# Keys of layer 1 sent through the block exchange of the probabilities instead of a TensorE transpose

**Profiler page.** How to read it: one execution, slowest core, us unless ns; L and a number is a source line. 1 busy time by engine, 2 the same in 40 slices (tenths; PEclk the granted TensorE clock), 3 DMA queues, 4 the chain that set the end, 5 groups by cost and what they waited for, 6 DMA issues and landing times.

```text
span 1394.4 us, 25996 instructions
## 1 busy us (share of the span) xinstructions
PE 1363.4 (98%) x7826; PEld 1194.3 (86%) x7826; DVE 1040.3 (75%) x1888; ACT 843.8 (61%) x2886; POOL 603.6 (43%) x947
## 2 busy tenths in 40 slices
PE   8999999999999999999999999999999999998987
PEld 7888888888888887878888888888888888887885
DVE  6777777777777778778777776786877868778876
ACT  5545454555555555577676676776766767667443
POOL 2313131313232237565454444554534445458854
PEclk9999999999999999999999999999999999999999
DMA  7343434343434353567677667766677666677001
GB/s 249 92 114 92 114 90 113 91 114 92 114 91 114 90 144 106 144 179 198 190 205 193 185 194 201 208 181 172 199 204 205 190 189 196 192 198 219 1 23 38
DMA packets 162807, 206.55 MB, mean 148 GB/s; under 512 B 18336, under 2 KB 115104, under 8 KB 162336
## 3 DMA queue, kind: packets, MB, share of 16 engines
q1 hardware_dynamic: 162720, 205.63, 52.6%
HBM read 129.53 MB, written 76.02 MB: 147 GB/s over the span
## 4 chain that ended last, share of the span: by engine, by line
PE 83%; DVE 6%; POOL 4%; issue 3%; ACT 2%; DMA 1%; SPq 0%; POOLq 0%; ACTq 0%
PE ps L615 22%; PE ps L540 18%; PE ps L518 12%; PE ps L501 11%; PE ps L600 9%; PE ps L574 6%; PE ps L567 3%; POOL pr L1442 1%; PE ps L569 1%; ACT pr L862 1%; DVE junk L1130 1%; ACT pr L938 1%; DVE PL L1070 1%; POOL hs L1473 1%; DMA PT<-turned_p 1%
## 5 line engine op out<-in xcount | busy, mean ns | idle before, releaser
L1440 POOL TENSOR_TENSOR pr<-pr,rsum 128x128 f32<-128x128 f32 (+1 forms) x128 | 66.0, 515 | 660.8 <-DVE rsum L1171 660.8
L862 ACT ACTIVATE pr<-ps,nbias,qsc 128x256 f32<-128x256 f32 x256 | 141.4, 562 | 105.8 <-DVE nbias L1293 104.2
L615 PE MATMUL ps<-woH,OH 128*128 128x512 f32 x512 | 201.1, 393 | 2.8 <-DVE OL L1070 2.2
L615 PE MATMUL ps<-woL,OH 128*128 128x512 f32 x512 | 200.0, 391 | 0.0
L615 PE MATMUL ps<-woH,OL 128*128 128x512 f32 x512 | 199.2, 389 | 0.0
L783 ACT ACTIVATE OH<-ps 128x512 fp32r<-128x512 f32 x128 | 76.7, 600 | 159.7 <-PE ps L600 159.7
L1442 POOL TENSOR_SCALAR pr<-pr,rsum 128x128 f32<-128x128 f32 (+1 forms) x384 | 171.7, 463 | 0.0
L1200 DVE STREAM_TRANSPOSE pT<-pr 128x512 f32<-128x512 f32 (+1 forms) x125 | 121.4, 971 | 48.3 <-POOL pr L1442 48.3
L540 PE MATMUL ps<-wkH,xH 128*128 128x256 f32 x512 | 149.8, 293 | 0.7 <-DVE VL L1070 0.7
L540 PE MATMUL ps<-wkH,xL 128*128 128x256 f32 x512 | 144.6, 282 | 0.0
L540 PE MATMUL ps<-wkL,xH 128*128 128x256 f32 x512 | 144.5, 282 | 0.0
(11 more groups left out here) (166 smaller groups left out, 4185.2 us busy)
## 6 DMA issues: line engine op xcount, KB each, us to landing
turned_p<-pT SPq DMA_DIRECT2D x244, 128.0 KB, 2.4
PT<-turned_p SPq DMA_DIRECT2D x61, 512.0 KB, 3.6
turned_qk<-qkT SPq DMA_DIRECT2D x256, 96.0 KB, 2.1
QKt<-turned_qk SPq DMA_DIRECT2D x64, 384.0 KB, 3.8
rawq<-in_wq SPq DMA_DIRECT2D x64, 256.0 KB, 3.3
rawko<-in_wo SPq DMA_DIRECT2D x64, 256.0 KB, 4.2
turned_p<-pT SPq DMA_DIRECT2D x256, 64.0 KB, 1.8
PT<-turned_p SPq DMA_DIRECT2D x64, 256.0 KB, 2.7
```

The costliest lines, as they stand in the source:

```text
L615: mm = pe.matmul(ps[:, B_Y, :], l, r, start=n == 0 and i == 0, stop=n == HPG - 1 and i == 2)
L862: x = act.activation(pr[:, h, :].rearrange("p (j k r) -> p k j r", j=2, k=4), keys, ACT.Exp, bias=nbias[:, h:h + 1], scale=qsc[:, b % 2, h ...
```

**Timings so far.**

| | before |
|---|---|
| median of 3 runs (lowest, highest) | 1396.82 us (1396.65, 1397.5) |
| profiled execution: time, span | 1396.23 us, 1394.4 us |
| TensorE busy, mean granted clock | 98% of the span, 0.997 |
| VectorE, ScalarE, GpSimd busy | 75%, 61%, 43% |
| TensorE's share of the chain that ended last | 83% |
| layer 1: write of turned probabilities, 4 x 64 KB | 1.8 us from issue to landing |
| layer 1: read back, 256 KB | 2.7 us from issue to landing |

**Task.**

```python
qkv = hidden_states @ w_qkv
q = qkv[..., :NH * D].reshape(B, S, NKV, G, D)
k = qkv[..., NH * D:NH * D + NKV * D].reshape(B, S, NKV, D)
v = qkv[..., NH * D + NKV * D:].reshape(B, S, NKV, D)
scores = jnp.einsum('bqhgd,bkhd->bhgqk', q, k) * scale
...
attn = jax.nn.softmax(scores + bias[None], axis=-1)
out = jnp.einsum('bhgqk,bkhd->bqhgd', attn, v).reshape(B, S, NH * D)
return out @ w_o
```

**Change tried.** TensorE transposes only the first two key tiles of layer 1. The others are turned in blocks by VectorE as a fifth tile beside the four of the probabilities, written and read back with them, and split from there: the high part by ScalarE behind the queries, the low part by VectorE behind the block transposes. So keys and values are projected three steps ahead instead of two, with a buffer of eight value tiles, and the special order near the end (`LAST_KV`, `kv_two`) is gone. VectorE's split of the next group's key and value weights moves from the end of b = 5 to behind the maximum of b = 5, ScalarE's from b = 5 to b = 4.

```diff
+TILES = (HPG + 1, HPG * 2)
...
+        def turned_k():
+            return PT[:, 0:TILES[0] * S].rearrange("p (q h c) -> p h q c", q=4, c=32)[:, HPG]
+        def key_by_pe(s):
+            return isinstance(s, int) and 0 <= s < 2
...
             def fetch_p(a, s):
-                n = HPG * (a + 1) * S
+                n = TILES[a] * S
                 need(sp, dve_p[a], (a + 1) * s)
+                if a == 0 and not (isinstance(s, int) and s == 0):
+                    sp.wait_ge(dve_k[0], min(s + 2, STEPS) if isinstance(s, int) else s + 2)
...
TensorE, first():
-                if early_kv:
+                if kv_early(g, b):
                     project_kv(0, g, b, 2)
...
-                if live(g, b, 1):
+                if live(g, b, 1) and key_by_pe(s + 1):
                     turn_keys(g, b)
-                if kv_one(g, b) and not early_kv:
-                    project_kv(0, g, b, 2)
+                if kv_one(g, b):
+                    project_kv(0, g, b, 3)
...
ScalarE, first(), behind the high queries:
+                if live(g, b, 1):
+                    need(act, sc_done[0], s)
+                    if key_by_pe(s + 1):
+                        act.wait_ge(kt_done, s + 2)
+                        high(KHL[:, (b + 1) % 2, 0, 0:S], ps[:, B_T, 0:S]).then_inc(act_k[0], 1)
+                    else:
+                        act.wait_ge(p_in[0], 16 * s)
+                        high(KHL[:, (b + 1) % 2, 0, 0:S].rearrange("p (q c) -> p q c", q=4), turned_k()).then_inc(act_k[0], 1)
...
-                if b == 5 and live(g, b, 0) and not last:
-                    split_wkv(g + 1)
+                if b == 4 and live(g, b, 0):
                     split_wkv(g + 1)
...
VectorE, turn_blocks_p():
+                x = dve.transpose(out[:, :, 0:HPG], pr[:, :, 0:S].rearrange("p h (k r) -> p k h r", r=32))
+                if live(g, b, 2):
+                    dve.wait_ge(act_kv[0], s + 3)
+                    x = dve.transpose(out[:, :, HPG:HPG + 1], kraw[:, b % 2, 0:1].rearrange("p j (k r) -> p k j r", r=32))
+                x.then_inc(dve_tp[0], 1)
...
VectorE, first():
-                if peeled(g) and s == LAST_KV + 1:
+                if b == 5 and live(g, b, 0):
                     split_wkv(g + 1)
...
-                if live(g, b, 1):
-                    dve.wait_ge(act_k[0], s + 2)
-                    low(KHL[:, (b + 1) % 2, 1, 0:S], ps[:, B_T, 0:S], KHL[:, (b + 1) % 2, 0, 0:S]).then_inc(dve_k[0], 1)
...
                 if live(g, b, 0):
                     turn_blocks_p(0, g, b)
+                if live(g, b, 1):
+                    dve.wait_ge(act_k[0], s + 2)
+                    keys = [KHL[:, (b + 1) % 2, i, 0:S] for i in range(2)]
+                    if key_by_pe(s + 1):
+                        low(keys[1], ps[:, B_T, 0:S], keys[0]).then_inc(dve_k[0], 1)
+                    else:
+                        high, lows_ = (k.rearrange("p (q c) -> p q c", q=4) for k in keys)
+                        low(lows_, turned_k(), high).then_inc(dve_k[0], 1)
...
-                if b == 5 and live(g, b, 0) and not (peeled(g) and s == LAST_KV + 1):
-                    split_wkv(g + 1)
```

More of the change, by code:

```diff
@@ L56 @@
 TAIL = STEPS - 3
-LAST_KV = STEPS - 4
 O_ORDER = (2, 3, 0, 1)
@@ L116, in build @@
         ps = top.enter_context(nc.psum_tensor("ps", [P, 8, 512], F32))
-        dP = [nc.dram_tensor(f"turned_p{a}", (2, 4, 32, 4, HPG * (a + 1) * 32), F32, kind="Internal").ap() for a in range(2)]
+        dP = [nc.dram_tensor(f"turned_p{a}", (2, 4, 32, 4, TILES[a] * 32), F32, kind="Internal").ap() for a in range(2)]
         dQK = nc.dram_tensor("turned_qk", (2, 4, 32, 4, (HPG + 2) * 32), F32, kind="Internal").ap()
@@ L140, in build @@
         VL = alloc(attn, "VL", [P, 4, 2, HD], F32R)
-        values = [(VH, VL), tuple(v[:, 0].rearrange("p h n -> p (h n)").rearrange("p (v j d) -> p v j d", v=B, j=2) for v in (QH, QL))]
+        values = [tuple(v.rearrange("p v j d -> p (v j) d").unsqueeze(2) for v in (VH, VL)), tuple(v[:, 0].rearrange("p h n -> p (h n)").rearrange("p (v j d) -> p v j d", v=B, j=2) for v in (QH, QL))]
         rawq = alloc(attn, "rawq", [P, HPG, NC, HD])
@@ L284, in turned_p @@
         def turned_p(a, j):
-            return PT[:, 0:HPG * (a + 1) * S].rearrange("p (q h j c) -> p j h q c", q=4, h=HPG, c=32)[:, j]
+            if a == 0:
+                return PT[:, 0:TILES[0] * S].rearrange("p (q h c) -> p h q c", q=4, c=32)[:, 0:HPG]
+            return PT[:, 0:TILES[1] * S].rearrange("p (q h j c) -> p j h q c", q=4, h=HPG, c=32)[:, j]
+        def turned_k():
+            return PT[:, 0:TILES[0] * S].rearrange("p (q h c) -> p h q c", q=4, c=32)[:, HPG]
+        def key_by_pe(s):
+            return isinstance(s, int) and 0 <= s < 2
         def by_q(v):
@@ L301, in values_of, with kv_early @@
         def values_of(a, s, b):
-            if a == 0 and isinstance(s, int) and s == STEPS - 1:
-                return [v[:, B - 1, 0:1] for v in values[1]]
-            return [v[:, b % (4 if a == 0 else B), 0:a + 1] for v in values[a]]
+            return [v[:, b % B, 0:a + 1] for v in values[a]]
         def kv_one(g, b):
-            return live(g, b, 2) and not (peeled(g) and B * g + b == LAST_KV + 1)
-        def kv_two(g, b):
-            return peeled(g) and B * g + b == LAST_KV
+            return live(g, b, 3) and not (peeled(g) and B * g + b < -1)
+        def kv_early(g, b):
+            return peeled(g) and -2 <= B * g + b < 0
         def q_slot(v, b):
@@ L700, in first @@
                 s = B * g + b
-                early_kv = peeled(g) and s == -2
                 if live(g, b, 0):
                     scores(0, g, b)
-                if early_kv:
+                if kv_early(g, b):
                     project_kv(0, g, b, 2)
@@ L718, in first @@
                     project_out(0, g, b)
-                if kv_two(g, b):
-                    project_kv(0, g, b, 3)
             def second(g, b):
@@ L892, in high_new_values @@
                     act.wait_ge(sc_done[0], STEPS - 4)
-                    act.wait_ge(kt_done, STEPS - 1)
+                    act.wait_ge(dve_tp[0], STEPS - 3)
                 if a == 1 and isinstance(s, int) and s == 1:
-                    act.wait_ge(kt_done, STEPS)
+                    act.wait_ge(dve_tp[0], STEPS - 2)
                 kv = ps[:, B_P1, 0:(a + 1) * 2 * HD].rearrange("p (j n) -> p j n", n=2 * HD)
                 par = b % 2
-                if a == 0 and isinstance(s, int) and s == STEPS - 1:
-                    act.wait_ge(sc_done[0], STEPS - 4)
                 high(values_of(a, s, b)[0], kv[:, :, HD:2 * HD])
@@ L940, in first @@
                     x.then_inc(act_exp[0], 1)
-                if live(g, b, 1):
-                    act.wait_ge(kt_done, s + 2)
-                    need(act, sc_done[0], s)
-                    high(KHL[:, (b + 1) % 2, 0, 0:S], ps[:, B_T, 0:S]).then_inc(act_k[0], 1)
+                if kv_early(g, b):
+                    high_new_values(0, s + 2, b + 2)
                 if q_live(0, g, b):
@@ L948, in first @@
                     high(QH[:, half, m], ps[:, q_bank(g, b), :], SCALE).then_inc(act_q[0], 1)
+                if live(g, b, 1):
[6 more added lines that the diff above has]
+                        high(KHL[:, (b + 1) % 2, 0, 0:S].rearrange("p (q c) -> p q c", q=4), turned_k()).then_inc(act_k[0], 1)
                 if kv_one(g, b):
-                    high_new_values(0, s + 2, b + 2)
+                    high_new_values(0, s + 3, b + 3)
                 if live(g, b, -1):
@@ L953, in first @@
                 crossing(second, g, b)
-                if b == 5 and live(g, b, 0) and not last:
-                    split_wkv(g + 1)
-                if kv_two(g, b):
-                    high_new_values(0, s + 3, b + 3)
+                if b == 4 and live(g, b, 0):
                     split_wkv(g + 1)
@@ L1198, in turn_blocks_p @@
                     dve.wait_ge(p_out[0], 64 * STEPS)
[L1199 to L1202, removed]
+                out = pT[:, 0:TILES[a] * S].rearrange("p (k m c) -> p k m c", k=4, c=32)
+                if a == 1:
+                    dve.transpose(out, pr[:, :, :].rearrange("p h (j k r) -> p k (h j) r", j=2, r=32)).then_inc(dve_tp[1], 1)
+                    return
+                x = dve.transpose(out[:, :, 0:HPG], pr[:, :, 0:S].rearrange("p h (k r) -> p k h r", r=32))
[3 more added lines that the diff above has]
+                x.then_inc(dve_tp[0], 1)
             def turn_blocks_q(g, b):
@@ L1257, in first @@
                     inverse_sums(0, s)
-                if live(g, b, 1):
-                    dve.wait_ge(act_k[0], s + 2)
-                    low(KHL[:, (b + 1) % 2, 1, 0:S], ps[:, B_T, 0:S], KHL[:, (b + 1) % 2, 0, 0:S]).then_inc(dve_k[0], 1)
+                if kv_early(g, b):
+                    low_new_values(0, s + 2, b + 2)
                 if q_live(0, g, b):
@@ L1267, in first @@
                     turn_blocks_p(0, g, b)
+                if live(g, b, 1):
```

(5 more changed lines are left out.)

**Effect.** New time over old: 1.0169, so slower.

| | before | after |
|---|---|---|
| median (lowest, highest) | 1397.16 us (1396.65, 1397.66), 4 runs | 1421.03 us (1417.65, 1423.01), 4 runs |
| ratio to before, 95% interval | | 1.0169 (1.0152 to 1.0186) |
| span, mean granted TensorE clock | 1394.4 us, 0.997 | 1419.3 us, 0.991 |

The kernel became slower by 1.7%, about 24 us. The page of the kernel after: busy time of each engine, and the chain that ended last.

What follows compares the result with a forecast made beforehand. The prediction took TensorE, never waiting between 120 and 440 us of layer 1, as the bound. Transposes removed save 6.9 us, weight-split waits cost 1.9, so 5 us less: 1392 us, range 1389 to 1397.

Steps and rivals of the forecast that it cites:

- 62 transposes are worth 0.112 us each, 6.9 us: TensorE, layer 1: removing 62 of 64 key transposes saves 0.112 us each, their share of the wait chain, 6.9 us.
- Keys behind the block transposes leave 0.4 us of slack to the scores: VectorE, layer 1: low keys end near 312.8 us, next scores load weights near 313.2, so some 0.4 us stays.
- Steps that split query weights make VectorE later by some 0.3 us, which fits: VectorE, layer 1: steps also splitting query weights run an estimated 0.3 us later over two steps, which barely fits.
- The weight split ahead of its use costs 0.27 us a group: Key and value weight split, once a group: ends after TensorE would load, about 0.27 us in 7 groups, 1.9 us.
- The projection moved ahead is only moved: Layer 1 key and value projection, moved one step ahead: claimed to be only moved, with no cost put on it.
- The strongest way to the other side: the scores wait for the low keys in every step, 12 us: Layer 1 loop through keys: 0.2 us over slack in 62 steps, 12 us, about 1404; slower by over 0.2%: 0.12.

**Why the prediction was wrong.**

Forecast was 1392 us (1389 to 1397), 5 us faster; measured 1421.03 us, 24 us slower. The main cause is a term that the sum did not have: VectorE's split instructions with two SBUF inputs now start just behind GpSimd's weight splits instead of just ahead, and stand still until those end. With GpSimd's splits held back behind VectorE's, and nothing else changed, the kernel took 1398.37 us against 1421.03, and a group of eight steps 68.3 us against 71.6: 20 us in six groups.

- **62 transposes are worth 0.112 us each, 6.9 us.** Right in size. In a step without a collision the first weight loads of the scores lie 8.52 us apart, against 8.63 before. The 270 ns of one transpose was no measure of it; its share of the chain of waits was.
- **Keys behind the block transposes leave 0.4 us of slack to the scores.** Right in the middle of layer 1, as long as nothing is held up: with GpSimd's splits held back the low keys end at 263.20 us and the scores load their weights at 263.66, behind the steps with splits at 255.13 and 255.19, and TensorE has no wait between 60 and 520 us. But the slack was counted against durations taken as fixed. In the kernel before, the low keys were ready 3.0 us early (310.25 against 313.28). Behind the transposes a delay of VectorE goes straight on: in the kernel after TensorE waited 1.5 us a group for low keys, 0.6 for low probabilities and 0.4 for nothing that the profile names, 2.5 of the 3.3 us that a group lost; the other 0.8 stand in no wait. Moving only the low keys back ahead of the transposes gave 1403.25 us, so this placement is the second half of the loss. At the ends of layer 1 the slack was not there at all (see the projection below).
- **Steps that split query weights make VectorE later by some 0.3 us, which fits.** This is the step that failed. It asked only whether VectorE has the time, not what it then meets; the cost of meeting GpSimd was put at nothing, and it was 3.3 us a group. In the kernel before, VectorE's query weights and probabilities started 0.10 and 0.07 us ahead of GpSimd's split. The change adds a 0.27 us transpose and the low keys in front of them, which makes the low probabilities 0.39 us later, and ScalarE, which no longer waits 0.55 us for TensorE's projection there, lets GpSimd's split start 0.43 us earlier. So they start 0.13 us and more behind it, and take 1.70 and 1.77 us instead of 0.68. The low keys moved into the same spot and, now read from SBUF instead of PSUM, can be held too: 0.85 and 1.33 us instead of 0.25. The kernel before with one transpose of 0.27 us added to VectorE, for which nobody waits, and its keys as they were, went from 1396.9 to 1401.3 us: its query weights and low probabilities were held in every group, while TensorE never waited for low keys between 60 and 520 us.
- **The weight split ahead of its use costs 0.27 us a group.** Right kind, too large: TensorE's weight load does wait 0.3 us for it in each of 7 groups, but that step (b = 5) takes 8.68 us instead of 8.52, so 0.16 us is lost, about 1.1 us in all.
- **The projection moved ahead is only moved.** Wrong at the start of layer 1. Even with GpSimd's splits held back, step 0 starts 3.0 us later than before (25.4 against 22.4 us). The traces show a third key and value projection (1.4 us) ahead of the first scores, and a wait of 1.1 us, before the second projection, for the low values that VectorE takes from the first; no run changed these alone. The rest of what is lost at the ends goes with the place of the keys: from step 0 to step 8 it is 0.9 us and from step 56 to 63 it is 2.2 us with the low keys behind the block transposes, where scores wait 1.5 to 2.5 us for them in single steps, but 0.2 us at either end with the low keys ahead of the transposes, collisions included. Together the ends eat what the groups bring: 3.9 up to step 8, - 4.1 in the six groups, + 2.2 in the last steps and + 0.7 behind layer 1 make + 2.7 us of span, which is why the kernel without collisions is no faster than before (1398.37 against 1396.9 us).
- **The strongest way to the other side: the scores wait for the low keys in every step, 12 us.** The wait was the right one, the frequency was not: in the six groups it came once a group, behind a collision, besides a few steps at the ends of layer 1.

**What to carry to other kernels.**

Before adding or moving work on VectorE, line up its two-input SBUF instructions with GpSimd's instructions in the same stretch: here the one that started first ran at its own speed, the other stood still, and a lead of 0.07 us that nothing enforces was enough to hide this. A semaphore that lets the engine with time to spare (here GpSimd) start second gave 23 us and brought no new wait of TensorE between 60 and 520 us. A change can also move the other engine: here GpSimd's splits came earlier because ScalarE, which feeds them, no longer waited. Slack counted from durations holds only where both engines' order is fixed; and a value that closes the loop to the next step belongs early in the engine's order, not behind its last work.

**What the runs showed of the hardware.**

- GpSimd's 128x512 float32 subtract took 1.26 to 1.30 us when it started first or alone, 1.75 us when VectorE's low probabilities had started 0.07 us before. VectorE's, 0.68 us alone, took up to 1.78 us. The loser pays, and either can be the loser.
- VectorE instructions that read one operand from PSUM were not held: with GpSimd's output-weight split running from 248.04 to 250.58 us, the bias add starting at 248.38 took 0.68 us (the kernel after with GpSimd's splits held back).
- Short instructions collide too: with the low keys moved ahead of the block transposes they fell beside GpSimd's normalisation (246.37 to 247.85 us) and took 0.41 us instead of 0.25.
- The granted clock was 0.96 in 520 to 560 us of the kernel after, with TensorE busy for 37.5 of the 40 us, and 1.00 in the same stretch of the kernel before (37.3 us busy) and of the kernel after with GpSimd's splits held back (33.5 us busy). 0.96 is a mean of full-speed (2.4 GHz) and half-speed (1.2 GHz) stretches. What made it fall is not shown.
